# A decoder layer on eight cores: the first tile's cross attention runs ahead, and its gate and up products lie between the second tile's cross attention steps

## What was changed

The first tile's cross attention is no longer woven with the second's: of the second tile's maxima products only four lie among its steps, and four behind its last attend step. The first tile's gate and up products are cut in two functions and put between the second tile's score and attend steps; in the first tile all four jobs use the `max_scores` banks, since the `scores` banks are in use. The spread of the second tile's queries goes wholly to VectorE (`spreads(1, 1)` has four heads and ScalarE none). The lists of VectorE, ScalarE and GpSimd are put in the matching order. No instruction of arithmetic is added or left out.

```diff
--- before.py
+++ after.py
@@ -157,9 +157,10 @@
             self.sin = sem("rot_by_sin")
             self.rot = sem("rotated")
 
-    def spreads(self, who):
-
-        return (range(self.G - 3), range(max(0, self.G - 3), self.G))[who]
+    def spreads(self, who, t):
+
+        on_act = max(0, self.G - 3) if t == 0 else 0
+        return (range(on_act), range(on_act, self.G))[who]
 
 
 def decoder_layer(nc, a, out):
@@ -317,12 +318,12 @@
     def wait_spread(eng, L, t):
 
         for who in range(2):
-            eng.wait_ge(L.spread[who], (t + 1) * len(L.spreads(who)))
+            eng.wait_ge(L.spread[who], sum(len(L.spreads(who, i)) for i in range(t + 1)))
             waits_alone(eng)
 
     def gate_bank(n):
 
-        return (psM, psX)[n % 2]
+        return psM if n < JOBS else (psX, psM)[n % 2]
 
     def max_banks(t):
 
@@ -539,11 +540,12 @@
         out_bias(C, 1)
         inverse_deviation(C, 0, 0)
         inverse_deviation(C, 0, 1)
+        hidden_low(0, 0)
+        hidden_low(0, 1)
+        hidden_low(0, 2)
         inverse_deviation(C, 1, 0)
-        for j in range(JOBS):
-            hidden_low(0, j)
-            if j == 1:
-                inverse_deviation(C, 1, 1)
+        inverse_deviation(C, 1, 1)
+        hidden_low(0, 3)
         hidden_low(1, 0)
         inverse_deviation(F, 0, 0)
         hidden_low(1, 1)
@@ -586,7 +588,7 @@
             if L is C:
                 act.wait_ge(S.xscore, S.STEPS * (t + 1))
                 fw.wait(act, ("wg", "wu")[t])
-            for h in L.spreads(0):
+            for h in L.spreads(0, t):
                 nc.scalar.activation(q3(L, t)[0:L.SPLIT, :, :, bass.ts(h, SEQ)].rearrange("r g b q -> r (g b) q"),
                                      Qr[t][:].rearrange("r g (b q) -> r (g b) q", q=SEQ), ACT.Copy,
                                      scale=head_rows[L][:, h:h + 1]).then_inc(L.spread[0], 1)
@@ -687,23 +689,30 @@
         rot_high(3)
         fw.split_high(act, "wd0")
         fw.split_high(act, "wd1")
-        spread_q(C, 1)
         for k in range(C.STEPS):
             probs(C, 0, k)
-            if k == C.NX + 1:
+            if k == C.NX + 2:
                 attn_high(C, 0, 0)
-        for k in range(C.STEPS):
-            probs(C, 1, k)
-            if k == 2:
-                attn_high(C, 0, 1)
-            if k == C.NX + 2:
-                attn_high(C, 1, 0)
+        attn_high(C, 0, 1)
         input_high(f_xtr, f_xhi, 0)
-        for j in range(JOBS):
-            gate_tanh(0, j)
-            if j == 1:
-                attn_high(C, 1, 1)
-            hidden_high(0, j)
+        gate_tanh(0, 0)
+        probs(C, 1, 0)
+        probs(C, 1, 1)
+        hidden_high(0, 0)
+        gate_tanh(0, 1)
+        probs(C, 1, 2)
+        probs(C, 1, 3)
+        hidden_high(0, 1)
+        probs(C, 1, 4)
+        gate_tanh(0, 2)
+        probs(C, 1, 5)
+        attn_high(C, 1, 0)
+        probs(C, 1, 6)
+        hidden_high(0, 2)
+        probs(C, 1, 7)
+        gate_tanh(0, 3)
+        attn_high(C, 1, 1)
+        hidden_high(0, 3)
         input_high(f_xtr, f_xhi, 1)
         for j in range(JOBS):
             gate_tanh(1, j)
@@ -765,7 +774,7 @@
             if L is C:
                 dve.wait_ge(S.xscore, S.STEPS * (t + 1))
                 fw.wait(dve, ("wg", "wu")[t])
-            for h in L.spreads(1):
+            for h in L.spreads(1, t):
                 nc.vector.tensor_scalar(q3(L, t)[0:L.SPLIT, :, :, bass.ts(h, SEQ)].rearrange("r g b q -> r (g b) q"),
                                         Qr[t][:].rearrange("r g (b q) -> r (g b) q", q=SEQ),
                                         head_rows[L][:, h:h + 1], None, ALU.mult).then_inc(L.spread[1], 1)
@@ -963,38 +972,40 @@
                 rot_low(3)
         shifts(C, 0)
         spread_q(C, 1)
-        for m in range(C.STEPS):
-            if m == C.STEPS - 2:
-                normalise(C, 0, 0)
-            maxima(C, 1, m)
+        normalise(C, 0, 0)
+        maxima(C, 1, 0)
+        maxima(C, 1, 1)
+        attn_low(C, 0, 0)
+        maxima(C, 1, 2)
+        normalise(C, 0, 1)
+        maxima(C, 1, 3)
+        residual(C, 0, 0)
+        maxima(C, 1, 4)
+        maxima(C, 1, 5)
+        attn_low(C, 0, 1)
+        normed(C, 0, 0)
+        maxima(C, 1, 6)
+        maxima(C, 1, 7)
+        residual(C, 0, 1)
         shifts(C, 1)
-        attn_low(C, 0, 0)
-        residual(C, 0, 0)
-        normalise(C, 0, 1)
-        normed(C, 0, 0)
-        attn_low(C, 0, 1)
-        residual(C, 0, 1)
+        normed(C, 0, 1)
+        input_low(f_xhi, f_xlo, 0)
+        gated(0, 0)
+        hidden(0, 0)
+        gated(0, 1)
+        hidden(0, 1)
         normalise(C, 1, 0)
-        normed(C, 0, 1)
         attn_low(C, 1, 0)
-        input_low(f_xhi, f_xlo, 0)
-        normalise(C, 1, 1)
-        add_residual(C, 1, 0)
-        gated(0, 0)
-        pair_sums(C, 1, 0)
-        hidden(0, 0)
-        variance(C, 1, 0)
-        plus_eps(C, 1, 0)
-        gated(0, 1)
-        normed(C, 1, 0)
-        hidden(0, 1)
-        attn_low(C, 1, 1)
         gated(0, 2)
         hidden(0, 2)
+        residual(C, 1, 0)
+        normalise(C, 1, 1)
+        normed(C, 1, 0)
+        gated(0, 3)
+        attn_low(C, 1, 1)
+        hidden(0, 3)
         residual(C, 1, 1)
-        gated(0, 3)
         normed(C, 1, 1)
-        hidden(0, 3)
         input_low(f_xhi, f_xlo, 1)
         add_residual(F, 0, 0)
         add_residual(F, 0, 1)
@@ -1174,24 +1185,31 @@
                                                res[t][:, r, bass.ts(ch, P)], ident)
             last.then_inc(done, 1)
 
-        def gate_up(t, j):
+        def gate_or_up(t, j, which):
             n = JOBS * t + j
             if j == 0:
                 pe.wait_ge(f_xlo, t + 1)
             if n == 0:
                 pe.wait_ge(C.mx, C.STEPS * NT)
-            banks = gate_bank(n)
-            for which, (w, done) in enumerate(((fw["wg"], f_gate), (fw["wu"], f_up))):
-                if n > 1:
-                    pe.wait_ge((f_act, f_hid)[which], n - 1)
-                elif n:
-                    pe.wait_ge(C.exp, C.STEPS * NT)
-                for h in range(HPJ):
-                    for k in range(EC):
-                        col = bass.ts(HPJ * j + h, P)
-                        last = mm3(banks[which][:, bass.ts(h, TOK)], w[0][:, k, col], w[1][:, k, col],
-                                   xs[t][0][:, k], xs[t][1][:, k], k == 0, k == EC - 1)
-                last.then_inc(done, 1)
+            elif n < JOBS:
+                pe.wait_ge((f_act, f_hid)[which], n)
+            elif n == JOBS:
+                pe.wait_ge(C.exp, C.STEPS * NT)
+            else:
+                pe.wait_ge((f_act, f_hid)[which], n - 1)
+            w, done = ((fw["wg"], f_gate), (fw["wu"], f_up))[which]
+            for h in range(HPJ):
+                for k in range(EC):
+                    col = bass.ts(HPJ * j + h, P)
+                    last = mm3(gate_bank(n)[which][:, bass.ts(h, TOK)], w[0][:, k, col], w[1][:, k, col],
+                               xs[t][0][:, k], xs[t][1][:, k], k == 0, k == EC - 1)
+            last.then_inc(done, 1)
+
+        def gate(t, j):
+            gate_or_up(t, j, 0)
+
+        def up(t, j):
+            gate_or_up(t, j, 1)
 
         def down(t, j):
 
@@ -1276,44 +1294,63 @@
         transpose_maxima(C, 0)
         for k in range(C.STEPS):
             scores(C, 0, k)
-            if 0 < k <= C.NX:
-                max_scores(C, 1, 2 * k - 2)
-                max_scores(C, 1, 2 * k - 1)
+            if k == C.NX + 1:
+                max_scores(C, 1, 0)
+                max_scores(C, 1, 1)
+            if k == C.NX + 2:
+                transpose_attn(C, 0, 0)
+            if k == C.NX + 3:
+                max_scores(C, 1, 2)
+                max_scores(C, 1, 3)
             if k:
                 attend(C, 0, k - 1)
-            if k == C.NX + 1:
-                transpose_maxima(C, 1)
-            if k == C.NX + 1:
-                transpose_attn(C, 0, 0)
         project_out(C, 0, 0)
+        attend(C, 0, C.STEPS - 1)
+        max_scores(C, 1, 4)
+        max_scores(C, 1, 5)
+        transpose_attn(C, 0, 1)
+        max_scores(C, 1, 6)
+        max_scores(C, 1, 7)
+        project_out(C, 0, 1)
+        transpose_maxima(C, 1)
+        fw.wait(pe, *fw.raw)
+        transpose_input(C, f_xtr, 0)
+        gate(0, 0)
+        up(0, 0)
         scores(C, 1, 0)
-        attend(C, 0, C.STEPS - 1)
-        for k in range(1, C.STEPS):
-            scores(C, 1, k)
-            attend(C, 1, k - 1)
-            if k == 2:
-                transpose_attn(C, 0, 1)
-            if k == 3:
-                project_out(C, 0, 1)
-            if k == C.NX + 2:
-                transpose_attn(C, 1, 0)
-        transpose_input(C, f_xtr, 0)
-        attend(C, 1, C.STEPS - 1)
+        scores(C, 1, 1)
+        gate(0, 1)
+        attend(C, 1, 0)
+        scores(C, 1, 2)
+        attend(C, 1, 1)
+        scores(C, 1, 3)
+        up(0, 1)
+        attend(C, 1, 2)
```

(36 more changed lines are left out.)

## The computation

```python
x = _layernorm(x + _L0_attn_ref(x, Wq, bq, Wk, bk, Wv, bv, Wo, bo))     # causal, ALiBi, 16 heads of 16
x = _layernorm(x + _L0_xattn_ref(x, ctx, pos, pos, Wq, Wkv, Wout, bout))  # axial rope, 32 heads of 8
x = _layernorm(x + _L0_ffn_ref(x, w_gate, w_up, w_down))
# x: (64, 64, 256) f32, ctx: (64, 64, 128)
...
# _L0_xattn_ref
q = (x @ Wq).reshape(b, n, N_HEADS, HEAD_DIM)
k, v = jnp.split(ctx @ Wkv, 2, axis=-1)
...
logits = jnp.einsum('bqhd,bkhd->bhqk', q, k) * scale
w = jax.nn.softmax(logits, axis=-1)
attn = jnp.einsum('bhqk,bkhd->bqhd', w, v)
return attn.reshape(b, n, N_HEADS * HEAD_DIM) @ Wout + bout
...
# _L0_ffn_ref: 256 -> 1024 -> 256
gated = jax.nn.silu(gate) * up
return jnp.einsum('bsh,dh->bsd', gated, w_down)
```

## Where the time went without the edit

| what | value |
|---|---|
| median of 3 runs | 173.02 us (172.21 to 173.71) |
| the profiled execution's own time | 174.12 us |
| its span on the slowest core (core 3) | 172.5 us |
| spans of the eight cores | 165.6 to 172.5 us |
| PE busy | 114.6 us (66%) |
| PEld busy | 97.4 us (56%) |
| DVE busy | 94.4 us (55%) |
| ACT busy | 55.1 us (32%) |
| POOL busy | 51.0 us (30%) |

### One profiled run, no edit

The page is one execution under the profiler, slowest core; times in us unless marked ns, Lnnn a source line. Parts: engine busy times, 40 slices in busy tenths (PEclk is TensorE's granted clock), DMA queues, the critical chain, the costliest instruction groups (busy, mean ns, idle before and its releaser), DMA issues.

```text
span 172.5 us, 3572 instructions; the slowest of 8 cores (165.6 to 172.5 us)
## 1 busy us (share of the span) xinstructions
PE 114.6 (66%) x1188; PEld 97.4 (56%) x1188; DVE 94.4 (55%) x191; ACT 55.1 (32%) x90; POOL 51.0 (30%) x61
## 2 busy tenths in 40 slices
PE   0099918017957698505335049779899999999960
PEld 0088905004634566504334037669689999999950
DVE  0007897257563597976399155625245763456453
ACT  0415230015222734531454071332461333032400
POOL 5602520087300254761207900001010435216202
PEclk9999995555696869985855555975999999999995
DMA  5683465784119774002301300000000000001001
GB/s 119 186 263 113 150 135 156 186 220 116 57 26 309 284 214 156 0 2 61 91 0 56 103 0 4 0 4 4 4 2 6 0 0 0 4 0 34 30 0 63
DMA packets 8834, 13.61 MB, mean 79 GB/s; under 512 B 1300, under 2 KB 7060, under 8 KB 8804
## 3 DMA queue, kind: packets, MB, share of 16 engines
q1 hardware_dynamic: 8592, 12.82, 25.9%
q0 software_dynamic: 224, 0.56, 1.3%
HBM read 10.67 MB, written 2.65 MB: 77 GB/s over the span
## 4 chain that ended last, share of the span: by engine, by line
PE 45%; DMA 23%; DVE 12%; issue 10%; ACT 4%; SPq 3%; DVEq 1%; POOL 1%; POOLq 0%; ACTq 0%
PE pv L1146 7%; DMA x_split_parts<-q 4%; DMA q_rows<-x_split_parts 4%; DMA q_rows<-s_split_parts 4%; PE chain L1031 4%; PE scores L1128 3%; DMA s_split_parts<-k 3%; DVE q L769 3%; PE max_scores L1100 3%; PE chain L1033 3%; DMA s_split_parts<-q 3%; PE chain L1032 3%; DMA probs<-in_s_wq 3%; PE max_scores L1031 3%; PE max_scores L1033 2%
## 5 line engine op out<-in xcount | busy, mean ns | idle before, releaser
L490 POOL TENSOR_TENSOR rstd<-rstd,minus_half 128x1 f32<-128x1 f32 x12 | 6.7, 557 | 64.2 <-DVE rstd L832 61.2
L602 ACT ACTIVATE probs<-scores 128x512 f32<-128x512 f32 x24 | 14.2, 597 | 22.3 <-PE scores L1128 22.0
L1146 PE MATMUL pv<-values,probs 128*64 128x64 f32 x384 | 18.7, 251 | 1.0 <-ACT probs L602 1.0
L1146 PEld LDWEIGHTS pv<-values,probs 128*64 128x64 f32 x384 | 16.6, 162 | 3.1 <-issue 2.5
L777 DVE TENSOR_REDUCE maxima<-max_scores 128x8 f32<-128x512 f32 x18 | 11.9, 687 | 6.9 <-PE max_scores L1100 6.8
L496 POOL TENSOR_TENSOR self_w_then_hidden<-s_k,self_w_then_hidden 128x512 fp32r<-128x512 f32 x7 | 9.0, 1290 | 13.1 <-ACT self_w_then_hidden L641 13.1
L769 DVE TENSOR_SCALAR q<-q_rows,small_inputs 96x2048 f16<-96x2048 f16 x10 | 8.4, 890 | 6.1 <-DMA q_rows<-x_split_parts 4.7
L473 POOL TENSOR_TENSOR rot<-rot,cos_sin 128x512 f32<-128x512 f32 x4 | 5.6, 1394 | 20.7 <-DMA cos_sin<-cos_sin_table 12.7
L1039 PE MATMUL chain<-q,probs 128*128 128x256 f32 x16 | 5.5, 507 | 8.5 <-ACT probs L645 8.5
L1128 PE MATMUL scores<-q,x_k 97*64 97x256 f16 x64 | 8.0, 342 | 4.6 <-DMA q<-maxima_t 4.6
L1123 PE MATMUL scores<-mask_k,ident_bf 128*128 128x512 bf16 x8 | 4.7, 588 | 9.1 <-DMA q<-maxima_t 9.1
(11 more groups left out here) (168 smaller groups left out, 354.7 us busy)
## 6 DMA issues: line engine op xcount, KB each, us to landing
probs<-in_late_w SPq DMA_DIRECT2D x2, 512.0 KB, 9.0
q<-in_f_wg SPq DMA_DIRECT2D x1, 1024.0 KB, 6.3
q<-in_f_wu SPq DMA_DIRECT2D x1, 1024.0 KB, 8.8
probs<-in_f_wd SPq DMA_DIRECT2D x2, 512.0 KB, 4.5
q<-in_x_T SPq DMA_DIRECT2D x2, 256.0 KB, 6.2
s_split_parts<-q SPq DMA_DIRECT2D x4, 128.0 KB
s_split_parts<-k SPq DMA_DIRECT2D x4, 128.0 KB
q_rows<-s_split_parts SPq DMA_DIRECT2D x2, 256.0 KB, 4.0
```

The lines of the kernel that those rows point to most:

```text
L602: nc.scalar.activation(PT[pr][:, bass.ts(x, 512)], psX[k % 2][:], ACT.Exp).then_inc(L.exp, 1)
L1146: last = nc.tensor.matmul(psO[pr][(h % 2) * SEQ:(h % 2 + 1) * SEQ, col:col + VW], PT[pr][:, bass.ts(h, SEQ)], vb(L, t)[:, pr, h * L.VS:h * ...
```

## Expected

TensorE was taken to bound the kernel from 100 to 165 us. Gate earlier -6.2, attention behind it +8, low clock +1.5, stalls near zero: about +3 us, so 176.0 us, range 172.0 to 179.5.

## Timing with the edit

The kernel now needs 5.0% more time.

The changed kernel takes 181.82 us (median, 180.33 to 182.19) against 172.84 us of the kernel before beside it; the ratio is 1.050, with a 95% interval of 1.042 to 1.058. The forecast had the side right (slower) and the size wrong: 176.0 us, with 179.5 us as its upper end.

A forecast was written before the change was run, and what follows sets the result against it.

The forecast's parts named there:

- its landmarks: Around the first gate: first tile's last attention step near 112.5 us, chain 11.5 us, gate start near 124 us.
- the chain at 11.5 us: From the first tile's last attention step to its first gate product: normalise to split, kept at 11.5 us.
- The gate starts earlier by 6.2 us: First tile's first gate product: starts near 124 us, 6.2 us earlier than before.
- The attention moved behind the gate costs 8 us: Behind the gate: eight score and attention steps at 0.88 us, a transpose and a projection add some 8 us.
- The gate begins at the low clock, 1.5 us of it: At the gate: TensorE idles most of 113 to 124 us, so the gate begins at the low clock, +1.5 us.
- Stalls among the woven steps near zero: Behind the gate: stalls on the single pair of banks near zero, as attention steps lie between.
- the loss that it had read from the kernel before: In the 5 us behind 115 us: granted clock 0.50, half the work done, 2.5 us lost.
- The strongest way to the other side: Before the gate: chain takes 7 us, gate starts at 119.5 with clock kept, kernel takes 170.5 us; no separate chance given.

## Afterwards

### Why the prediction was right on the side and wrong on the size

The main cause of the 9.0 us: the change moves the second tile's attention behind the first gate product, and so lays bare the first tile's chain of small dependent instructions (normalise, project, residual, variance, power, normalise, transpose, split). In the median of the cores TensorE was idle for 1.6 of the 11.1 us from the last attend step to the gate before, as it had the second tile's attention to do; now it is idle for 7.7 of 12.6 us. With the chain cut from the changed kernel (the gate reads an input that is ready long before) the ratio to the kernel before fell from 1.050 to 1.024 (interval 1.009 to 1.039), and the way from the first tile's first score step to the end of the last down product by 5.8 us of the 9.4 us that it had grown by; the same cut in the kernel before gave 0.6 us only (ratio 0.992). With both tiles' chains cut and two pairs of instructions of ScalarE swapped, the woven kernel took 1.000 times what the kernel before takes (interval 0.996 to 1.004).

The forecast named this mechanism, and on core 6, which begins its first score step within 0.1 us of the core that the forecast read, its landmarks held: it put the first tile's last attend step at 112.5 us (measured 112.75), the chain at 11.5 us (12.4) and the gate at about 124 us (125.16). What failed is the sum, -6.2 + 8 + 1.5 + 0 = +3.3 us (gate earlier, attention behind it, low clock at the gate, stalls), in which every term was too kind; in the median of the cores they measure:

- The gate starts earlier by 6.2 us: it was 4.1 us. 1.0 us went to the low clock within the gap: with 34 or 46 extra products in the gap to keep the clock up, the way from the first score step to the gate took 23.7 or 23.6 us in place of 24.6, and 23.6 us (124 less 100.45) is what the forecast had; 1.1 us because the forecast took the gain from one core whose stretch before was 29.8 us, where the median is 28.7 us.
- The attention moved behind the gate costs 8 us: with the clock held up by the 46 extra products the way from the gate to the end took 47.6 us, 2.7 us of it idle; before it was 36.3 us with 0.1 us idle. So it is 47.6 - 2.7 - 36.2 = 8.7 us of work.
- The gate begins at the low clock, 1.5 us of it: the first gate and up products took 5.4 us, and 3.1 us with TensorE kept busy up to them, so 2.3 us; with the part in the gap, the 46 extra products gave back 3.2 us in all. The forecast took only a part of the loss that it had read from the kernel before, without a reason.
- Stalls among the woven steps near zero, "as attention steps lie between": this was the step that failed worst. TensorE waits 2.7 us there. The argument looked at the banks alone, and the banks were indeed no trouble: no wait is for one. It left out that ScalarE and the tile's other chain have orders of their own. Two exponentials stood in ScalarE's list behind a tanh and a split of a job that TensorE had not finished (0.33 and 0.89 us); put ahead of them, both waits went and 1.3 us of idle time with them. The other two (1.17 and 0.32 us) are for the second tile's chain: between its last projection and its transposes the list now has two down products, where it had a gate, an up and two down products. That this is the reason is read from the list; no run put those products back.

These are the parts of the 2.1 + 0.7 + 0.8 + 2.7 = 6.3 us that the sum lacked; -4.1 + 8.7 + 2.3 + 2.7 is 9.6 us, against 9.4 us between the kernels' stretches and 9.0 us between their times.

The Trainium skill (Perfetto Trace Analysis, section Matmuls) asks that independent groups of matmuls rotate through different PSUM banks. Here the first tile's four jobs share one pair, and the trace shows no wait for it; in the list attention steps lie between a product and the next one on the same bank.

The strongest way to the other side, that the chain takes 7 us once the second tile's work is out of its way, did not come: some of that work is still in it. On core 6 the second half's normalised attention is ready at 113.81 us, but TensorE's transposes of it stand behind a group of maxima products that waits for a bank, and start at 114.89 us; ScalarE's split is ready at 115.82 us, but VectorE does two maxima reductions first, and the other split starts at 117.07 us. Without these two delays, some 0.9 and 1.1 us, and without the 1.0 us of low clock the chain would take about 9.4 us: an estimate from core 6's timeline, as no run moved those instructions. And with the chain cut altogether the gate still began 7.2 us behind the last attend step, as it also waits for the second tile's last maxima. So 7 us was hardly in reach, but by this estimate 2 us of the loss lay in where the second tile's maxima were put.

### What to carry to other kernels

Work that "runs in between" two stages of a tile may be what hides the tile's dependent chain: before moving it, lay the chain out from its last big product to the next, and count what the busiest engine has left to do in it. When a list is rewoven, go through every engine's list for an instruction that stands behind another stage's wait; free buffers alone don't make the weave dense. A gap also costs the clock behind it: here 3.2 us, which throwaway products in the gap gave back, on top of the idle time.

### What the runs showed of the hardware

An instruction of VectorE can be held by one of GpSimd. The normalisation of 128 x 256 takes 0.41 us, but 1.23 us where GpSimd's 128 x 512 subtraction (1.27 us, begun 0.19 us earlier) ran beside it; it ended 0.15 us behind that one, on all eight cores alike. The Trainium skill (SBUF — State Buffer, section Who interferes with whom) says that the two share a pair of ports, that whichever of them issues first has it for the whole instruction, and that a VectorE instruction in a two-port mode waits until then. The trace agrees in that the whole instruction was held; it does not show the mode in which the normalisation ran. By 1.23 - 0.41, an estimate, 0.8 of the 1.17 us that TensorE waited ahead of the second tile's transposes come from this; no run took the subtraction away.

The clock came down although TensorE had been kept busy to within 3 us of the gate: with 34 extra products in the gap, the last ending at 121.2 us (core 6), it was 1.00 from 115 to 120 us, and after 0.63 us of work in the 2.9 us ahead of the gate the first 15 products took 0.41 us or more each, at the lower of the two levels (1.2 GHz), and later ones 0.28 us. So it was on seven of the eight cores; on one the clock stayed up with the same list. With 12 products more ahead of the gate it stayed at the upper level (2.4 GHz) on all eight. The Trainium skill (TensorE: Matmul & The Clock Gate, section What's actually happening) says that "the default state is throttled, and activity releases the throttle"; the runs agree, and the one core shows that the list alone does not decide it.
